# Causal mask in a macaron block's attention: step rows in the score matmul and a select on GpSimd instead of mask matmuls, and values multiplied two groups behind the scores

**Profile.** The page is one execution under the profiler, slowest core; times in us unless marked ns, Lnnn a source line. Parts: engine busy times, 40 slices in busy tenths (PEclk is TensorE's granted clock), DMA queues, the critical chain, the costliest instruction groups (busy, mean ns, idle before and its releaser), DMA issues.

```text
span 778.7 us, 12573 instructions
## 1 busy us (share of the span) xinstructions
PE 748.2 (96%) x4792; PEld 539.2 (69%) x4792; DVE 447.8 (58%) x617; ACT 357.3 (46%) x701; POOL 40.7 (5%) x73
## 2 busy tenths in 40 slices
PE   4999999999999987999999999998899999999998
PEld 3788887888888754555655555554488788888886
DVE  4734366544777568877677777760177543453443
ACT  3433224434166600566677676677624333333331
POOL 4100010000212120000000000000021000000000
PEclk9999999999999995899999999999999999999999
DMA  8222622222015572450441514001002223223241
GB/s 306 85 81 90 274 82 82 94 108 81 1 54 203 196 188 35 87 93 9 87 72 24 94 27 68 5 5 43 1 2 81 82 85 117 82 85 118 81 135 54
DMA packets 23870, 67.99 MB, mean 87 GB/s; under 512 B 3060, under 2 KB 12148, under 8 KB 23364
## 3 DMA queue, kind: packets, MB, share of 16 engines
q1 hardware_dynamic: 23824, 67.36, 29.9%
HBM read 56.60 MB, written 12.06 MB: 88 GB/s over the span
## 4 chain that ended last, share of the span: by engine, by line
PE 91%; DVE 4%; ACT 3%; DMA 1%; issue 1%; SPq 0%; ACTq 0%; DVEq 0%
PE ring_ps L546 13%; PE ring_ps L548 13%; PE ring_ps L547 12%; PE bank L736 9%; PE bank L721 9%; PE bank L546 7%; PE bank L547 7%; PE bank L548 7%; PE ring_ps L674 6%; PE bank L725 3%; DVE maxp L1125 3%; PE ring_ps L681 2%; ACT probs L914 1%; PE ring_ps L696 1%; PE bank L652 1%; DMA raw<-w_ffn 1%
## 5 line engine op out<-in xcount | busy, mean ns | idle before, releaser
L914 ACT ACTIVATE probs<-bank 128x512 f32<-128x512 f32 (+3 forms) x366 | 160.3, 496 | 114.9 <-PE bank L725 90.8
L1125 DVE TENSOR_REDUCE maxp<-ring_ps 128x2 f32<-128x1024 f32 (+4 forms) x153 | 171.1, 1158 | 53.8 <-PE ring_ps L681 28.0
L546 PE MATMUL ring_ps<-xnT_hi,gu_hi 128*128 128x512 f32 x352 | 140.0, 398 | 3.0 <-DVE xnT_lo L963 2.7
L548 PE MATMUL ring_ps<-xnT_hi,gu_lo 128*128 128x512 f32 x352 | 139.5, 396 | 0.0
L547 PE MATMUL ring_ps<-xnT_lo,gu_hi 128*128 128x512 f32 x352 | 139.3, 396 | 0.0
L721 PE MATMUL bank<-rows 54*128 54x512 f32 (+3 forms) x366 | 125.4, 412 | 1.6 <-ACT probs L914 1.4
L674 PE MATMUL ring_ps<-rows 52*128 52x512 f32 (+3 forms) x384 | 109.2, 451 | 7.4 <-DVE maxp L1125 7.3
L721 PEld LDWEIGHTS bank<-rows 54*128 54x128 f32 x366 | 60.5, 188 | 65.4 <-ACT probs L914 62.1
L1004 DVE TENSOR_TENSOR hid<-ring_ps,silu 128x512 f32<-128x512 f32 x44 | 30.4, 691 | 100.5 <-PE ring_ps L548 95.0
L839 ACT ACTIVATE hid_hi<-hid 128x512 fp32r<-128x512 f32 x44 | 27.8, 632 | 129.1 <-DVE hid L1004 129.1
L736 PE MATMUL bank<-probs,v_aug 128*32 128x512 f32 (+3 forms) x768 | 82.1, 499 | 3.4 <-ACT oT L898 2.1
(11 more groups left out here) (92 smaller groups left out, 872.7 us busy)
## 6 DMA issues: line engine op xcount, KB each, us to landing
raw<-w_ffn SPq DMA_DIRECT2D x44, 768.0 KB, 4.4
qk_scr<-parts SPq DMA_DIRECT2D x4, 2048.0 KB, 7.1
rows<-qk_scr SPq DMA_DIRECT2D x28, 256.0 KB
rows<-qk_scr SPq DMA_DIRECT2D x36, 128.0 KB
raw_qkv<-w_qkv SPq DMA_DIRECT2D x1, 3072.0 KB, 11.3
x_tok<-x SPq DMA_DIRECT2D x8, 256.0 KB, 5.6
y<-x_tok SPq DMA_DIRECT2D x8, 256.0 KB, 3.6
xn<-w_out SPq DMA_DIRECT2D x1, 1024.0 KB, 4.7
```

The source lines that it names most:

```text
L546: pe.matmul(dst, a_hi, b_hi, start=start, stop=False)
L548: return pe.matmul(dst, a_lo, b_hi, start=False, stop=stop)
L914: act.activation(probs[:, u % 3, h, 0:width], bank_b(s, u, h)[0][:, 0:width], ACT.Exp).then_inc(probs_done, 1)
L1125: dve.reduce_max(dst, src, AX_X).then_inc(ring_a_used, 1)
```

**Old kernel.**

| quantity | before |
|---|---|
| time, median of 3 runs | 781.49 us (779.1 to 784.31) |
| the profiled execution's own time | 780.53 us |
| its span | 778.7 us |
| TensorE busy | 748.2 us (96%) |
| VectorE busy | 447.8 us (58%) |
| ScalarE busy | 357.3 us (46%) |
| GpSimd busy | 40.7 us (5%) |
| mean granted TensorE clock, share of full | 0.982 |
| chain that ended last: share of TensorE | 91% |
| score matmuls of line 721 | 366 recorded, 125.4 us busy |
| mask matmuls of line 725 | 484 recorded, 63.5 us busy |
| value matmuls of line 736 | 768 recorded, 82.1 us busy |

**Task.**

```python
x = x + 0.5 * ffn(layernorm(x))
...
scores = jnp.einsum('bqhd,bkhd->bhqk', q, k) * scale
rel = pos[None, :] - pos[:, None]
bias = slopes[:, None, None] * rel.astype(jnp.float32)
scores = jnp.where(causal[None, None], scores + bias[None], -jnp.inf)
probs = jax.nn.softmax(scores, axis=-1)
attn = jnp.einsum('bhqk,bkhd->bqhd', probs, v).reshape(B, S, D)
...
x = x + 0.5 * ffn(layernorm(x))
```

**Modification.** The two mask matmuls behind a diagonal score block are gone. Instead the operands of the score matmul get 7 more rows ("stairs"): on the query side -1e30 where the query's step of 16 lies below n, on the key side 1 where the key's step is n or more, so that every pair whose key lies in a later step of 16 than its query is pushed down. Since these rows may act on the diagonal block alone, the score matmul of a diagonal group is cut in two, the first 128 queries with 61 rows and the rest with 54. What is left above the diagonal inside the steps of 16 is set to zero after the exponential, by a select on GpSimd, two for each diagonal group with two heads each. The values are multiplied two groups behind the scores, and the reading of the outputs moves with them. The stair rows are loaded once into each of the four slots of rows, with 8 transfers a slot. The mask matmuls of the row maxima stay, and the fill of the maxima's buffer is a memset in place of a load.

```diff
+STEP = 16
+N_STEPS = P // STEP - 1
+ROWS_DIAG = N_ROWS + N_STEPS
 ...
 LAG = 6
+BEHIND = 2
 ...
-OUT_PLACE = {1: LAG + 2, 0: (LAG + HT + 2) % NG}
+OUT_PLACE = {1: LAG + 1 + BEHIND, 0: (LAG + HT + 1 + BEHIND) % NG}
 ...
-        constants = ((steps, steps_in), (mask, mask_in), (maxp, floor_in), (lnw, ln_w), (lnb, ln_b))
+        constants = ((steps, steps_in), (mask, mask_in), (lnw, ln_w), (lnb, ln_b))
         V_LEAD = len(v_ps)
+        n_stairs_dma = 8
 ...
+            def load_stairs(slot):
+                for c in range(2):
+                    for a in range(2):
+                        for j in range(2):
+                            sp.dma_start(rows[slot][a * RG + N_ROWS:a * RG + ROWS_DIAG, c, j, :].bitcast(F32),
+                                         stair_scr[c]).then_inc(rows_in[slot], 16)
 ...
             load_rows(0, slice(HALF, S))
+            load_stairs(0)
             load_rows(1)
+            load_stairs(1)
             sp.wait_ge(v_clipped, NT)
             for s in range(NQ):
                 move_max(s)
@@ -492,6 +515,8 @@
                     if s + 2 >= SLOTS:
                         sp.wait_ge(pv_done, NG * (s + 3 - SLOTS))
                     load_rows(s + 2)
+                    if s + 2 < SLOTS:
+                        load_stairs(s + 2)
 ...
+            def mask_probs(s, u):
+                for i in range(2):
+                    pool.wait_ge(probs_done, (s * NG + u) * QH + 2 * (i + 1))
+                    block = probs[:, u % 3, 2 * i:2 * i + 2, 0:P]
+                    pool.affine_select(block, block, [[0, 2], [1, P]], ALU.is_ge, 0.0, base=0,
+                                       channel_multiplier=-1).then_inc(probs_masked, 1)
+            for s in range(NQ):
+                for u in DIAGONAL:
+                    mask_probs(s, u)
 ...
-                own, j = slice(h % 2 * RG, h % 2 * RG + N_ROWS), h // 2
-                ins = pe.matmul(ps[:, 0:width], rows[slot][own, 1, j, kt * P:(kt + 1) * P],
-                                rows[slot][own, 0, j, q0:q0 + width], start=True, stop=not diag)
-                for k in range(2 if diag else 0):
-                    own = slice(h % 2 * RG, (h % 2 + 1) * RG)
-                    ins = pe.matmul(ps[:, 0:P], mask[own, k, :], steps[own, k, :], start=False, stop=k == 1)
+                j = h // 2
+                for first, last, n in ((0, P, ROWS_DIAG), (P, width, N_ROWS)) if diag else ((0, width, N_ROWS),):
+                    own = slice(h % 2 * RG, h % 2 * RG + n)
+                    if first < last:
+                        ins = pe.matmul(ps[:, first:last], rows[slot][own, 1, j, kt * P:(kt + 1) * P],
+                                        rows[slot][own, 0, j, q0 + first:q0 + last], start=True, stop=True)
                 ins.then_inc(ring_b_done, 1)
             def values(s, u):
                 b, kt, q0, diag = KEY_GROUPS[u % NG]
-                pe.wait_ge(probs_done, s * (NG * QH) + QH * (u + 1))
+                if diag:
+                    turn = len(DIAGONAL) * (s + u // NG) + DIAGONAL.index(u % NG)
+                    pe.wait_ge(probs_masked, 2 * turn + 2)
+                else:
+                    pe.wait_ge(probs_done, s * (NG * QH) + QH * (u + 1))
                 if kt == 0:
 ...
                 for p, place in enumerate(steps_of(s)):
                     u = p - LAG
-                    active = s >= 0 and u in groups_of(s)
-
-                    behind = s > 0 and (active or u == 0) or active and u > 0
+                    group = s * NG + u
                     for h in range(QH):
                         for use in place[h]:
                             if s >= 0 or k >= EARLY:
                                 ring_a_use(s, k, use, (s + 1) % SLOTS)
                             k += 1
-                        if h == QH - 1 and behind:
-                            if s == 0 and u == 1:
+                        if h == QH - 1 and 0 <= group - BEHIND < NQ * NG:
+                            if group == BEHIND:
                                 pe.wait_ge(v_clipped, NT)
-                            values(s, u - 1)
-                        if active:
+                            values(s, u - BEHIND)
+                        if 0 <= group < NQ * NG:
                             if u == 0 and h == 0:
                                 pe.wait_ge(max_in[s % SLOTS], 32 * (s // SLOTS + 1))
                             scores(s, u, h, (s if u >= 0 else s - 1) % SLOTS)
 ...
-                    if u == 0 and s > 0:
-                        read_outputs(s - 1, 1)
-                    if u == HALF_END[0] + 1:
-                        read_outputs(s, 0)
+                        if h == 1 and u == BEHIND - 1 and s > 0:
+                            read_outputs(s - 1, 1)
+                        if h == 1 and u == HALF_END[0] + BEHIND:
+                            read_outputs(s, 0)
 ...
+def _stairs():
+    step = np.arange(S) % P // STEP
+    n = np.arange(1, N_STEPS + 1)[:, None]
+    return np.stack([np.where(step < n, np.float32(MASKED), np.float32(0.0)), (step >= n).astype(np.float32)])
```

More of the change, by code:

```diff
@@ L96 @@
 HALF_END = (HT - 1, NG - 1)
+DIAGONAL = [g for g in range(NG) if KEY_GROUPS[g][3]]
 LAG = 6
+BEHIND = 2
 def groups_of(s):
@@ L164, in use_base, with macaron_block @@
     return sum(n_uses(r) for r in range(-1, s))
-def macaron_block(nc, x_in, w_ffn, w_qkv, w_out, ln_w, ln_b, ident_in, steps_in, mask_in, floor_in,
+def macaron_block(nc, x_in, w_ffn, w_qkv, w_out, ln_w, ln_b, ident_in, steps_in, mask_in, stairs_in,
                   bias_q, bias_k, out):
@@ L267, in macaron_block @@
                     for i, n in enumerate((N_BIAS, N_BIAS + PARTS))]
+        stair_scr = nc.dram_tensor("stair_scr", (2, N_STEPS, S), F32, kind="Internal").ap()
         ident_loaded = sem("ident_loaded")
@@ L284, in macaron_block @@
         v_ones = sem("v_ones")
+        maxp_floor = sem("maxp_floor")
         ln_stats = sem("ln_stats")
@@ L324, in macaron_block @@
         probs_done = sem("probs_done")
+        probs_masked = sem("probs_masked")
         pv_done = sem("pv_done")
@@ L437, in _ @@
                              src.rearrange("g a r j t -> (g a r j) t")).then_inc(bias_moved, 16)
+            sp.dma_start(stair_scr, stairs_in).then_inc(bias_moved, 16)
             load_ffn(0)
@@ L465, in _ @@
                     sp.wait_ge(qk_done, 2 * NT)
-                    sp.wait_ge(bias_moved, 2 * 16)
+                    sp.wait_ge(bias_moved, 3 * 16)
                     load_rows(0, slice(0, HALF), rows_early)
@@ L527, in _ @@
             pool.memset(v_aug[:, :, :], 1.0).then_inc(v_ones, 1)
+            pool.memset(maxp[:, :, :, :, :], MASKED).then_inc(maxp_floor, 1)
             for l in range(1, 4):
@@ L764, in step @@
                 if s < NQ - 1:
-                    pe.wait_ge(rows_in[(s + 1) % SLOTS], 16 * n_rows_dma * ((s + 1) // SLOTS + 1))
+                    pe.wait_ge(rows_in[(s + 1) % SLOTS], 16 * (n_rows_dma * ((s + 1) // SLOTS + 1) + n_stairs_dma))
                 k = 0
@@ L1107, in _ @@
                         ln_rest(3, 2 * t + c)
-            dve.wait_ge(const_in, 16 * len(constants))
+            dve.wait_ge(maxp_floor, 1)
             def reduce_unit(ps, unit):
@@ L1259, in _constants @@
     return {"ident": eye, "ident_b": _bf16_bits(halves(eye)), "mask": _bf16_bits(halves(upper)),
-            "masks": np.full((P, 2, NT, 2, 2), MASKED, np.float32),
+            "masks": _stairs(),
             "bias_q": bias_q, "bias_k": bias_k}
```

**After the run.** New time over old: 1.0393, so slower.

The changed kernel takes 813.14 us (median of 4 runs, 807.07 to 817.79) where the one before takes 782.42 us, a ratio of 1.0393 with a 95% interval of 1.0302 to 1.0484. The profiled execution took 809.52 us, its span is 807.8 us. Its mean granted TensorE clock is 0.928 of full, against 0.982; in the two slowest executions, 816.77 and 817.79 us, it is 0.914.

The account below looks back on a forecast made before the run. TensorE was taken to bound attention in all but the last of eight steps, which ScalarE bounds. A gain of 20 us in seven steps plus about 1 us in the last, less 5 us, gave 765 us, range 754 to 777.

Parts of the forecast that it names:

- TensorE bounds the attention stage: Attention stage, where the change acts: TensorE busy 29.95 of 30 us, VectorE 22.34, ScalarE 20.63.
- the strongest rival I named, the select being slow: Diagonal groups: select takes 1.5 us or more, values wait some 5 us a step, about 805 us; slower by over 1%: 0.06.
- ScalarE bounds the last step: Last of eight attention steps: ScalarE, busy 24.04 of 30 us, sets the pace, so only about 1 us is gained.
- 2.8 us a step at full clock: Diagonal score blocks: mask matmuls removed save 5.4 us a step, split score matmuls add 2.6, net 2.8 us.
- 5 us of the whole: Deducted from the gain for VectorE's maxima and ScalarE's exponentials nearing their limits and a longer end of the last step.
- The values, one more group behind, keep the select off the path: Diagonal groups: two selects take 1.2 us against groups of about 2.6 us, with a whole group left for them.
- my 0.6: Forecast time in us of one GpSimd select on 256 elements, from a subtraction of 2048 elements taking 4.58 us.

**Why the prediction was wrong.**

The forecast was 765 us, 16.5 us less than the kernel before; the kernel took 813 us. The main cause of the slowdown is TensorE's clock. Before, the profiled execution has about 27 us at half of the 2.4 GHz, after it has 116 us, 89 us more: 24 at the start of attention, 27 in the middle steps and 38 in the last step. Executions of one and the same kernel at different clocks show 0.33 to 0.42 us of time for each microsecond at half clock (one kernel took from 806.9 to 862.2 us as its mean clock went from 0.932 to 0.859). Within the profiled execution it is the same: two steps with 27 us at half clock took 10.3 us more than two at full clock, 0.38 us for each. 89 us at these prices are 29 to 37 us, and the measured loss is 31 us in the medians and 29 us between the profiled executions. At the clock of before the changed kernel would take, by this estimate, some 772 to 780 us, and 778 us by the 0.35 of its own executions, where the one before took 780.5. So of the 48 us between forecast and result some 31 are the clock, and the rest is gain that didn't come.

The Trainium skill, "TensorE: Matmul & The Clock Gate", section "Terms", puts the penalty at the throttled time times (1 - K/N), one half at this level. These traces stay below that, at 0.33 to 0.42. The reason was not tested; it may be that a slower TensorE hides waits for other engines, which hold 12% of a step's chain at full clock.

**"TensorE bounds the attention stage."** Right at full clock for the kernel before, which had TensorE busy for 29.95 of 30 us. What the step left out is that TensorE's rate is not fixed: the granted clock is 0.50 or 1.00 in every short stretch but those in which it changes, and how long it is at 0.50 differs from kernel to kernel. The same page of the Trainium skill, in "Part 1: The HAM clock gate (the 'warmup' mystery)", has a clock gate that holds the array at one of two rates by how busy it has been recently. These traces agree on the two levels; they don't settle what makes the clock fall, as told below. That the clock could fall was to be read: the profile before has 27 us at half clock, from 291 to 318 us, where TensorE waited for the row maxima, and its last step has stretches with TensorE busy only 0.93 of 2 us. A sum that takes work and not waiting from such an engine has to carry a term for the clock. Mine had none, and the strongest rival I named, the select being slow, was the wrong one; that its 805 us lies near the result is chance. The remark that ScalarE bounds the last step was too strong as well: TensorE is busy there for 26.20 of 30 us against ScalarE's 24.04, and holds about two thirds of the chain of waits from 522 to 561 us.

**"2.8 us a step at full clock."** The removal was sized well: the score and mask matmuls hold 12.6 us of a step in the chain of waits before and 10.1 us after, 2.5 us less, and a split diagonal block takes 0.46 us where it took 0.53 us with its masks. What failed is the step from work removed to time gained. A step came down by 0.3 us only, from 31.5 to 31.2 us. Two things took the rest. The new order, values two groups behind the scores, costs 1.0 us a step by itself. And the mask change by itself gives less than it removes: 0.5 us a step with the values one group behind (31.0 us), 1.1 us if the select is left out too (30.4 us), and 1.3 us with the new order (31.2 us, against 32.5 us for the new order with the old masks). I had given 5 us of the whole back to the other engines. In the chain VectorE, and ScalarE with its exponentials and output reads, went from 0.4% to 12.4% of a step, 3.9 us. Although each was busy only about 70% of the time, TensorE works in order with three banks of scores and two buffers of maxima ahead of it, so when it is done sooner it meets their results unfinished (this reading fits the chains; no run gave it a deeper ring to try it). With the mask change alone, values one group behind, the exponentials rose from 0.1 to 3.8 us of the chain.

**"The values, one more group behind, keep the select off the path."** Right: a select took 0.41 us against my 0.6, and all waits for it came to 1.8 us of the span. One group behind, it costs 0.6 us a step (31.0 us, and 30.4 us with the select left out). What I took for free was the order that does this.

**What I didn't price: the order itself.** With nothing but the values moved to two groups behind in the kernel before, and the output turns and reads with them, a step took 32.5 us instead of 31.5 and the kernel 800.5 us instead of 784. Between the profiled executions, 18 us apart, the seven steps hold 9.0 us, 7 of them by the longer step at full clock, and the part behind them 10.7 us, with 31 us at half clock there where the kernel before has none, 0.35 us for each. The largest new wait in the step is one for VectorE's maxima, 1.2 us. The changed table puts the output turn of the first half into the group that holds the turn of the maxima and two units of maxima. That this meeting is its cause is not shown, and one number speaks against it: with that turn moved one group further the changed kernel took 806.9 us at a mean clock of 0.932, and without the move 807.1 us at 0.930. The other three executions with the moved turn had lost so much clock (0.859 to 0.883) that they can't tell.

**The two parts are each slower.** The order alone is 2.3% slower, the mask change alone 1.6% (95% interval 1.3 to 1.9%), both together 3.9%. The mask change alone gains 3.4 us over the seven steps and loses 17 us behind them, at half clock from 533 to 581 us, where the kernel before is at full clock.

**What stays open is what makes the clock fall.** The missing mask matmuls alone are not it. Put back as dummies, whose results are overwritten, in the changed kernel, they took the profiled execution from 116 to 42 us at half clock and from 809.5 to 789.9 us, although they cost 1.2 us a step; three other executions of that kernel stayed at 0.942 to 0.957. In the kernel with the mask change alone the same dummies gave nothing back: 805.5 us against 795.6, 81 us at half clock against 82. And with all mask matmuls in place but the new order, the clock fell too. Ahead of the falls in the last step TensorE waits for another engine: for ScalarE with the order alone (busy 1.03 of 2 us around the fall) and in the changed kernel (1.16 of 2 us), and with the mask change alone more for the select on GpSimd than for ScalarE (busy 1.13 and 1.16 of 2 us from 528 to 532 us). But the kernel before has such a wait too, busy 0.93 of 2 us, with no fall behind it, and its mean clock was 0.973 or more in all 20 executions beside the experiments. Nor does a shorter wait decide it in the middle steps: the changed kernel's fall at 362 us follows a wait of 0.45 us for the exponentials, and the same wait, 0.44 and 0.45 us, stands at 434 and 465 us with the clock full. My guess is that the kernel stands near an edge that several small changes cross.

A small rest: until the first transpose of the maxima the kernels with stair rows took 307.9 to 309.6 us and the two without 304.8 and 306.2. In each kernel with stair rows TensorE waits there once for their transfers, for 2.0 to 2.3 us, which is about that difference. The prediction had no term for these transfers.

**What to carry to other kernels.**

Before taking matmuls out of a kernel that keeps TensorE just busy, look at the granted clock's row and at the places where TensorE waits: if the clock has already fallen once, price a fall (here 0.33 to 0.42 us for each microsecond at half clock) beside the work saved. For an in-order engine at 99% busy, don't count removed work as gained time until the chain of waits says that the results it consumes would be there earlier: of 2.5 us removed from a step here, with partners at 70% busy, the mask change gave 0.5 to 1.3 us. Run a change of order alone before it is combined with another change; this one took 1.0 us a step back. When comparing such kernels, put the mean clock of every execution beside its time, and compare a step at full clock with a step at full clock.

**What the runs showed of the hardware.**

- The granted clock of one program differs between executions on the same chip, with this much effect: 776.3 to 794.1 us at clocks of 0.977 to 0.944, and 806.9 to 862.2 us at 0.932 to 0.859. The kernel before stayed at 0.973 to 0.982 and 780.3 to 784.2 us in the 20 executions taken beside the experiments.
- Adding 512 bf16 matmuls of 64 rows by 128 columns, whose results are overwritten, went with a lower median of the changed kernel, 802.8 us (789.9 to 809.0) against 813.1 us (807.1 to 817.8).
- A stretch of 2 us with TensorE busy for 0.93 us left the clock at full in one kernel, and one with 1.03 us busy was followed by half clock for 31 us in another.
- Half clock lengthened the time by 0.33 to 0.42 us for each of its microseconds.
- A select on GpSimd over 128 x 256 float32 took 0.406 us.
